# Alternating VectorE's tap operations between tiles in a spectral convolution block

## What was changed

In windows 2 to 7 VectorE's seven taps of tile 2 (c), six of tile 0 (a) and first four of tile 1 (b) stood as c, then a, then b; they now follow a string of letters. The number of operations and where the list is cut are the same. Windows 0 and 1 get a string of their own, with six instead of three taps of tile 1 ahead of the product of tile 2. On ScalarE, in windows 2 to 7, tile 0's centre moves from the first slot of part 1 to the last of part 0, half of tile 1's centre from slot 1 of part 2 to slot 0, the other half stays in slot 1, and the two halves of tile 2's GELU move from slots 2 and 3 to slots 3 and 4. The products m[0] to m[3] stay in their slots.

```diff
-                        (m[0], l1, m[1][:1], m[1][1:], []),
-                        (c0, [], m[2][:1], m[2][1:], []),
-                        (m[3], c1, g2nd[:1], g2nd[1:], []),
+                        (m[0], l1, m[1][:1], m[1][1:], c0),
+                        ([], [], m[2][:1], m[2][1:], []),
+                        (m[3] + c1[:1], c1[1:], [], g2nd[:1], g2nd[1:]),
                         (h0 + h1, h2, l2, g0[:1], g0[1:]),
...
-                if w >= 2:
-                    return c + a + b[:4], b[4:], [lambda: product(2), lambda: product(0)]
-                ops = a[:-2]
-                for n in range(2):
-                    ops += a[len(a) - 2 + n:len(a) - 1 + n] + c[n:n + 1]
-                c = c[2:]
-                ops += c[:-3]
-                for n in range(3):
-                    ops += c[len(c) - 3 + n:][:1] + b[n:n + 1]
-                b = b[3:]
-                return ops, b, [lambda: product(2), lambda: product(0)]
+                order = "cccacaccacabababb" if w >= 2 else "aaacacacacabcabcabcbcbb"
+                of = {"a": iter(a), "b": iter(b), "c": iter(c)}
+                return [next(of[k]) for k in order], list(of["b"]), [lambda: product(2), lambda: product(0)]
```

## The computation

```python
# x: (2, 384, 256, 256) f32, 8x8 patches
g = _gn(x)                                          # 32 groups
t = einsum('bchw,oc->bohw', g, w_in)                # 384 -> 384
tf = rfft2(patches(t)) * fft_filter
t = irfft2(tf)
t = conv3x3_depthwise(t, w_dw)                      # 9 taps a channel
x1, x2 = t[:, :192], t[:, 192:]
out = x + einsum('bchw,oc->bohw', gelu(x1) * x2, w_out)
```

## Baseline

| what | value |
|---|---|
| median of 3 runs | 916.41 us |
| profiled execution, slowest core | 930.2 us (a span; the cores reach from 911.0 to 930.2 us) |
| span of core 3 in it | 914.6 us |
| busy in the span: DVE / PE / ACT | 801.5 us (86%) / 628.4 us (68%) / 409.1 us (44%) |
| core 3, 566 to 632 us: DVE / PE / ACT busy of 66 us | 64.82 / 65.08 / 52.09 us |
| DMA issue acc<-tmp, 1024 KB, core 3, 564 to 700 us, issue to landing | 9.0 us |
| one scalar_tensor_tensor tap on 128x2032 | 2.33 us |

### One profiled run, no edit

How to read it: one execution, slowest core, us unless ns; L and a number is a source line. 1 busy time by engine, 2 the same in 40 slices (tenths; PEclk the granted TensorE clock), 3 DMA queues, 4 the chain that set the end, 5 groups by cost and what they waited for, 6 DMA issues and landing times.

```text
span 930.2 us, 9965 instructions; the slowest of 8 cores (911.0 to 930.2 us)
## 1 busy us (share of the span) xinstructions
PE 628.4 (68%) x3629; PEld 573.3 (62%) x3629; DVE 801.5 (86%) x939; ACT 409.1 (44%) x698; POOL 72.4 (8%) x83
## 2 busy tenths in 40 slices
PE   0165500000020099998988999999999999999997
PEld 0155400000020088898988999999999999998455
DVE  4688889788978738999999999999999999997883
ACT  0033300000010002546767678688787777765322
POOL 0000000000000000010230120120110101200001
PEclk9975555555555589999999999999999999988887
DMA  8999999999999800055698898898896987797607
GB/s 268 322 325 329 332 323 306 338 342 340 341 339 339 264 1 1 18 88 79 151 180 136 182 230 201 201 231 195 213 232 159 258 205 195 170 222 160 195 1 220
DMA packets 60484, 200.76 MB, mean 216 GB/s; under 512 B 27716, under 2 KB 29844, under 8 KB 41492
## 3 DMA queue, kind: packets, MB, share of 16 engines
q1 hardware_dynamic: 42340, 151.56, 49.8%
q0 software_dynamic: 18096, 48.57, 29.0%
HBM read 149.58 MB, written 25.36 MB: 188 GB/s over the span
## 4 chain that ended last, share of the span: by engine, by line
PE 30%; DMA 28%; DVE 27%; issue 9%; ACT 3%; SPq 1%; POOL 0%; DVEq 0%; ACTq 0%
DMA t_buf<-in_x_all 23%; DVE acc L1284 12%; DVE y L1169 8%; PE ps L748 6%; DMA acc<-tmp 5%; PE ps L802 5%; PE ps L711 4%; PE ps L712 3%; PE ps L713 3%; PE ps L680 3%; DVE tf L1240 2%; DVE acc L1299 1%; PE ps L779 1%; PE ps L783 1%; PE ps L782 1%
## 5 line engine op out<-in xcount | busy, mean ns | idle before, releaser
L1284 DVE SCALAR_TENSOR_TENSOR acc<-t_buf,taps,acc 128x2032 f32<-128x2032 f32 (+5 forms) x216 | 385.7, 1790 | 6.5 <-ACT acc L952 2.8
L1169 DVE BATCH_NORM_STATS2 y<-t_buf 128x6 f32<-128x512 f32 x366 | 224.2, 680 | 61.9 <-DMA t_buf<-in_x_all 56.9
L680 PE MATMUL ps<-dft_s,xt 128*128 128x128 f32 x822 | 132.0, 304 | 156.5 <-DMA xt<-in_x_px 156.5
L680 PEld LDWEIGHTS ps<-dft_s,xt 128*128 128x128 f32 x822 | 128.2, 220 | 163.0 <-DMA xt<-in_x_px 158.0
L711 PE MATMUL ps<-wi_hi,bx_hi 128*128 128x384 f32 x345 | 127.3, 369 | 1.5 <-DVE tf L1240 1.3
L845 ACT ACTIVATE bx_hi<-ps 128x384 fp32r<-128x384 f32 x115 | 56.7, 493 | 162.8 <-PE ps L680 159.6
L712 PE MATMUL ps<-wi_lo,bx_hi 128*128 128x384 f32 x345 | 117.4, 340 | 0.0
L713 PE MATMUL ps<-wi_hi,bx_lo 128*128 128x384 f32 x345 | 117.3, 340 | 0.0
L748 PE MATMUL ps<-dftt_s,tf 128*128 128x128 f32 (+1 forms) x816 | 108.7, 279 | 10.0 <-DVE tf L1240 10.0
L748 PEld LDWEIGHTS ps<-dftt_s,tf 128*128 128x128 f32 x816 | 105.9, 195 | 12.7 <-DVE tf L1240 12.6
L873 ACT ACTIVATE t_buf<-ps,beta 128x512 f32<-128x512 f32 (+1 forms) x102 | 69.7, 684 | 74.5 <-PE ps L748 74.1
(11 more groups left out here) (100 smaller groups left out, 794.5 us busy)
## 6 DMA issues: line engine op xcount, KB each, us to landing
t_buf<-in_x_all SPq DMA_DIRECT2D x88, 1024.0 KB, 16.1
xt<-in_x_px SPq DMA_DIRECT2D x68, 384.0 KB, 7.1
y<-in_x_own POOLq DMA_DIRECT2D x18, 1024.0 KB, 12.1
out<-y SPq DMA_DIRECT2D x18, 1024.0 KB, 7.2
tmp<-tmp POOLq DMA_DIRECT2D x12, 1024.0 KB, 8.2
acc<-tmp POOLq DMA_DIRECT2D x12, 1024.0 KB, 9.6
t_buf<-in_x_all SPq DMA_DIRECT2D x8, 256.0 KB, 14.6
y<-in_x_own POOLq DMA_DIRECT2D x3, 600.0 KB, 15.1
```

Source lines behind the costliest of these rows:

```text
L680: mm = nc.tensor.matmul(dft_bank(n)[:, k * P:(k + 1) * P], xt[:, u % XRING, q, k * P:(k + 1) * P], dft_s[:], start=(k == 0), stop=(k == KT ...
L1169: ins = nc.vector.bn_stats(bnst[:, at:at + 6], ring[:, n % RING, i * BN:(i + 1) * BN])
L1284: nc.vector.scalar_tensor_tensor(dst, src, weight, dst, ALU.mult, ALU.add).then_inc(tap[k], 1)
```

## Measured

Run time went up by 8.8%.

The changed kernel takes 996.13 us, the median of 5 runs, against 916.3 us for the kernel before: a ratio of 1.088, 95% interval 1.086 to 1.090. It is slower by 8.8%. The first view is the page of the changed kernel, its busy shares and four groups of its part 5.

A forecast was written before the change was run, and what follows sets the result against it. The prediction took VectorE and TensorE, both almost without idle time, to bound the six windows with DMA taps. 13 + 1.3 - 0.8 less about 1 gave 12.3 us per window, six times 74 us: 990 us, range 960 to 1020.

The forecast's parts named there:

- both VectorE and TensorE are without slack in these windows: Windows with DMA taps: VectorE 64.82 and TensorE 65.08 us busy of 66, so lost time is hardly won back.
- a pair of taps of different tiles takes 4.57 instead of 4.70 us: VectorE's back-to-back taps: six of seven same-tile pairs per window become mixed, saving 6 x 0.13 = 0.8 us per window.
- the DMA would land 9.1 us after tile 2's last tap: Accumulation into acc starts only after that tap, now ending near 599.6 us; ScalarE's waiting product is released near 608.7.
- The whole chain to the ready centre: From tile 2's last tap, about 599.6 us, over DMA and ScalarE's work to tile 1's centre, ready near 615.4.
- about 13 us: VectorE idles this long per window, wanting tile 1's centre at 602.3 us when it is ready near 615.4.
- Tile 0's centre: Tile 0's first tap moves to 581.7 us, its centre is done near 583: 1.3 us more per window.
- about 1 us of waits for TensorE vanishes: In each window with DMA taps, waits for TensorE of about 1 us vanish, taken off the 13.5 us loss.
- windows 0 and 1 count as zero: The first two windows were counted as neither gaining nor losing time.
- The sum: Per window 13 + 1.3 - 0.8 = 13.5 us, less about 1 us: 12.3 us, six times 74 us.
- The case on the other side: Other engines' lead absorbs ScalarE's wait, tile 1's centre comes in time; only pairs count, 5 us: 911 us.

## Looking back

### Why the prediction was right, and where its terms were off

The main cause of the 8.8% is an order of taps that stretches a chain from VectorE over a DMA that GpSimd starts and over ScalarE back to VectorE. In windows 2 to 7 tile 2's last tap moved from seventh to tenth place. An accumulating DMA may start only after it, and ScalarE, which works in program order, waits for that DMA before a product: 10.52 us a window instead of 2.63. Behind that wait stands tile 1's centre tap, and VectorE wants it two places earlier than before: it stood idle 11.70 us a window for it, and the window grew from 64.5 to 78.6 us. With only the tap order of these windows put back the kernel took 916.51 us, 0.9964 of the kernel before; with the centre done ahead of ScalarE's wait and the waiting product two slots later it took 922.65 us, 1.0031, with the alternating order whole.

- That both VectorE and TensorE are without slack in these windows, so that a stop isn't won back: held. After the window with the stop the next one begins with the same lag; the period is 78.6 us in each of windows 3 to 6.
- That a pair of taps of different tiles takes 4.57 instead of 4.70 us, six times a window: the size held, the count did not. The window had six pairs of one tile and not seven, five of them were mixed, and in two of the five VectorE waited between the taps; three gained, 0.4 us and not 0.8. The Trainium skill, page "VectorE: DVE Perf Modes", section "The DRAIN you can't avoid", reports that chained operations took as long with a semaphore after each as without. Here a tap of the same tile, which waits for the tap just before it and updates the same acc, starts 2.37 us after it, and one of another tile 2.24 us after it; the measurement decides for such pairs. Which of the two, the wait or the shared acc, costs the 0.13 us, no run separates.
- That the DMA would land 9.1 us after tile 2's last tap: it took 8.3 us (623.78 to 632.06). The whole chain to the ready centre was put at 15.8 us (599.6 to 615.4) and measured 14.4. ScalarE's work behind the DMA took 6.1 us and not 6.7, since the four copies between the halves of the centre overlap and take less than the sum of their durations. So the wait of "about 13 us" for tile 1's centre was 11.70 us. The mechanism was right, the size 1.3 us too large.
- Tile 0's centre, 1.3 us forecast: 1.24.
- That about 1 us of waits for TensorE vanishes: this step failed. They grew from 0.84 to 2.34 us a window. The term assumes that TensorE is ahead once VectorE has stood still, and TensorE was ahead: at the end of the window it stood still for VectorE's next filter product, 1.92 us where it had been 0.92. But it came back with a granted clock of 0.55 for the next 3.8 us, where it had kept 1.00 after the shorter stop, and took 4.84 instead of 3.23 us to the pair that VectorE wanted next.
- That windows 0 and 1 count as zero: this step failed too. Their new string saved 4.2 us on core 3 (85.02 to 80.81 us). Two waits of 1.41 and 1.38 us, in which VectorE's tile 2 product stood for a GELU, are gone; more taps now stand ahead of that product. The other 1.4 us are not assigned.
- The sum: 12.3 us a window were forecast (its own terms, 13.5 less 1, give 12.5), 13.8 measured (82.82 over 6), which makes 74 forecast and 82.8 measured; the 4.2 us of windows 0 and 1 go the other way. Within the window the wait for tile 1's centre was put too large and the pairs' gain too, and the waits for TensorE too small. That the total of 996 us came so close to 990 is therefore partly luck: terms that were off in opposite directions offset each other.
- The case on the other side, in which the lead of the engines takes up ScalarE's stop, is refuted in both its halves: with the centre out of the way the kernel still lost 5.2%, most of it over TensorE's bank.

Two forecasts about altered kernels missed. With tile 1's centre done ahead of ScalarE's wait, 930 us were expected if VectorE's wait for the centre is the cost, at least 975 if ScalarE's stop is, and 966.7 us came. The two aren't rivals but branches of one stop: TensorE's wait for a bank, 7.1 us in that kernel, was taken for a mere neighbour of the centre's and reached VectorE as a wait of 6.9 to 8.1 us. With the waiting product moved as well, 912 us (904 to 920) were expected and 922.65 came, because the later product delayed tile 0's own DMA and VectorE's product behind it, 4.9 us in five windows, and because six pairs were counted as gaining where four do.

### What to carry to other kernels

An order change that saves 0.13 us a pair has to be checked for what it does to the last operation of each group: who may start only after it, and what stands behind that in an in-order engine. Here a last tap three places later made an 8.3 us transfer late, and everything listed behind that wait, needed or not, came late with it. Tasks that wait for a slow transfer belong as far back in an in-order list as their own consumers allow, behind the short ones that others wait for; moving them costs too if it delays the next transfer, as in the kernel with the waiting product two slots later, where 0.3% was left.

### What the runs showed of the hardware

TensorE's stop costs TensorE more than its length. The view gives the busy time of each engine in four stretches of the changed kernel on core 3; after PE, PEld, DVE, ACT and POOL comes the granted clock:

```profile
core 3: us, PE busy (x) PEld busy (x) DVE busy (x) ACT busy (x) POOL busy (x), PEclk, DMA share, GB/s
597.00:628.00 31.00, 31.00 (x202) 29.59 (x200) 27.16 (x18) 18.27 (x29) 2.90 (x5) 1.00 0.63 171
628.00:636.00 8.00, 0.10 (x1) 0.00 (x0) 0.00 (x0) 3.94 (x5) 0.99 (x2) 0.73 1.04 194
636.00:642.00 6.00, 5.70 (x18) 5.22 (x19) 3.82 (x3) 4.09 (x8) 0.00 (x0) 0.50 0.97 192
642.00:660.00 18.00, 17.84 (x112) 16.40 (x111) 17.94 (x12) 11.87 (x21) 3.91 (x3) 1.00 0.74 185
```

Busy without a gap, TensorE had the full clock, its 2.4 GHz level. After 8 us of standing still it worked from 636 to 642 us at 0.50, the 1.2 GHz level, and then at 1.00 again. The stretch from the first output matmul (L779) to the last matmul of the next pair (L696) took 6.10 us there (636.30 to 642.40), and 3.51 us before (604.65 to 608.16): 2.6 us more for each stop. The Trainium skill, page "TensorE: Matmul & The Clock Gate", section "What's actually happening", says that an idle array falls back to 1.2 GHz and that activity releases it to 2.4 GHz; the trace agrees, with 0.50 after the stop and 1.00 later. In this window VectorE does not feel the 2.6 us, since it stands for tile 1's centre meanwhile and waits for TensorE nowhere in the rest of the window. In the kernel with the early centre (966.7 us) it does: there the six us behind the stop read 0.50 as well, and VectorE waited 8.07 us behind a stop of 7.14. That some 2.6 of the 8.07 are the clock's is an estimate from the rows above.

Short stops at the end of a window show the same, and not each time. In the kernel before, stops of 0.9 to 1.1 us left the clock at 1.00 and VectorE's first wait for TensorE behind them at 0.24 to 0.26 us; one of 3.10 us was followed by 0.63 over 4.3 us and a wait of 1.22. In the changed kernel four stops of 1.92 us were each followed by 0.55 to 0.57 over some 4 us and a wait of 1.26 to 1.28. With ScalarE's list put back and the new order kept, one stop of 1.92 us left the clock at 1.00 and the wait at 0.26, and one of 1.93 was followed by 0.63 and 1.25. So the wait goes with the clock and not with the length of the stop.

The accumulating DMA of 1024 KB took 8.04 us in the chain of the changed kernel and not the 9.0 us seen before. The core's DMA engines moved 154 GB/s meanwhile (624 to 632 us), against 284 before (592 to 601 us). That the lighter load is the reason was not tried.
